# By-source record scatters taken out of the relational attention's loop and put behind gathers and into projections

**Trace summary.** The page is one execution under the profiler, slowest core; times in us unless marked ns, Lnnn a source line. Parts: engine busy times, 40 slices in busy tenths (PEclk is TensorE's granted clock), DMA queues, the critical chain, the costliest instruction groups (busy, mean ns, idle before and its releaser), DMA issues. The chain is left out here.

```text
span 9303.5 us, 124679 instructions
## 1 busy us (share of the span) xinstructions
PE 4702.2 (51%) x20884; PEld 3548.9 (38%) x20885; DVE 4089.5 (44%) x13679; ACT 1835.7 (20%) x5176; POOL 6350.7 (68%) x6566
## 2 busy tenths in 40 slices
PE   0000055654755656885565553555555565355554
PEld 0000044443644445434444432444444444244453
DVE  7785055554311114326666654222222221555554
ACT  0000000000100001215555552000000000355553
POOL 2777777776677775767666656777767777277771
PEclk9999987776877777997777776777777777655555
DMA  1001045555333343344333332333343334333333
GB/s 50 2 2 38 2 151 156 156 156 132 118 105 104 105 102 77 117 159 114 107 107 109 107 83 72 105 104 105 105 93 105 105 105 100 105 80 79 79 79 69
DMA packets 446907, 894.64 MB, mean 96 GB/s; under 512 B 148278, under 2 KB 265268, under 8 KB 439732
## 3 DMA queue, kind: packets, MB, share of 16 engines
q0 software_dynamic: 276352, 607.67, 25.6%
q1 hardware_dynamic: 170164, 282.83, 9.1%
HBM read 767.69 MB, written 108.83 MB: 94 GB/s over the span
## 5 line engine op out<-in xcount | busy, mean ns | idle before, releaser
L563 POOL DMA_INDIRECT g_rows<-h,g_idx x1664 | 1594.1, 958 | 547.2 <-issue 505.6
L621 PE MATMUL g_part<-g_rows,g_hot 128*128 128x257 f32 (+1 forms) x3328 | 1216.8, 544 | 867.5 <-DMA g_rows<-h,g_idx 860.8
L621 PEld LDWEIGHTS g_part<-g_rows,g_hot 128*128 128x128 f32 x3328 | 927.9, 286 | 1124.4 <-issue 918.2
L1075 POOL DMA_INDIRECT k_x<-l_rows,l1a_idx x832 | 825.6, 992 | 389.2 <-issue 221.7
L1075 POOL DMA_INDIRECT k_x<-l_rows,l3a_idx x832 | 800.9, 963 | 405.3 <-issue 231.6
L216 POOL DMA_INDIRECT rec_dst<-so_rec_ring,so_addr_ring x781 | 773.7, 991 | 385.6 <-issue 240.0
L563 POOL DMA_INDIRECT l2r_rows<-support,l2r_idx x832 | 788.7, 948 | 279.6 <-issue 252.8
L563 POOL DMA_INDIRECT l2d_rows<-support,l2d_idx x832 | 789.3, 949 | 260.9 <-issue 253.1
L1212 PE MATMUL l1a_part<-k_x,l1a_hot 128*128 128x264 f32 x1664 | 657.0, 519 | 545.6 <-DVEq L1408 393.1
L621 PE MATMUL l2d_part<-l2d_rows,l2d_hot 128*128 128x256 f32 x1664 | 617.6, 551 | 446.7 <-DMA l2d_rows<-support,l2d_idx 441.0
L621 PE MATMUL l2r_part<-l2r_rows,l2r_hot 128*128 128x256 f32 x1664 | 610.1, 546 | 451.3 <-DMA l2r_rows<-support,l2r_idx 448.5
(11 more groups left out here) (424 smaller groups left out, 8458.5 us busy)
## 6 DMA issues: line engine op xcount, KB each, us to landing
g_keyrow<-edge_keys SPq DMA_DIRECT2D x104, 512.0 KB, 4.1
l_rows<-l1p_out SPq DMA_DIRECT2D x49, 1056.0 KB
g_rows<-h,g_idx POOLq DMA_INDIRECT x1664, 2.8
l1a_local_row<-edge_locals SPq DMA_DIRECT2D x52, 512.0 KB
l3a_local_row<-edge_locals SPq DMA_DIRECT2D x52, 512.0 KB
k_x<-l_rows,l1a_idx POOLq DMA_INDIRECT x832
l2d_rows<-support,l2d_idx POOLq DMA_INDIRECT x832, 2.7
l2r_rows<-support,l2r_idx POOLq DMA_INDIRECT x832, 2.7
```

The lines of the kernel that those rows point to most:

```text
L563: pool.indirect_dma_start(out=rows[:, j, u, 0:width], out_offset=None, in_=table, in_offset=bass.IndirectOffsetOnAxis(ap=idx[:, j, u:u + 1 ...
L621: nc.tensor.matmul(flat(part[:, bass.ds(buckets[u] % RUNS, 1), 0:cols]), hot[:, j, u, :], rows[:, j, u, 0:cols], start=False, stop=True, s ...
L1075: pool.indirect_dma_start(out=rows[:, slot * GA + u, :], out_offset=None, in_=table, in_offset=bass.IndirectOffsetOnAxis(ap=idx[:, j, u:u ...
```

**Starting point.**

| | before |
|---|---|
| median of 3 runs | 9301.92 us |
| the profiled execution, its span | 9305.23 us, 9303.5 us |
| busy: PE / DVE / ACT / POOL | 4702.2 / 4089.5 / 1835.7 / 6350.7 us |
| DMA, mean over the span | 96 GB/s |
| 4500 to 5500 us (inside `l1a`): PE / DVE / ACT / POOL busy | 592.11 / 675.12 / 575.19 / 687.08 us |
| the same stretch: granted clock of TensorE, DMA share | 0.77, 0.41 |

**Task.**

```python
edge_index = jnp.stack([src, dst])
h = jnp.maximum(_layernorm(x, axis=-1), 0.0)
x = x + _L0_gnn_ref(h, ..., edge_index)                # two neighbour means with projections
h = jnp.maximum(_layernorm(x, axis=-1), 0.0)
x = x + _L1_gnn_ref(h, ..., edge_index, edge_type_8)   # attention, a table of rows for each of 8 relations
h = jnp.maximum(_layernorm(x, axis=-1), 0.0)
x = x + _L2_gnn_ref(h, edge_index, edge_type_11, ...)  # out[row] += w * support[col]; out[col] += w * support[row]
h = jnp.maximum(_layernorm(x, axis=-1), 0.0)
x = x + _L3_gnn_ref(h, src, dst, ...)                  # attention with 2 heads
```

**Patch.** The two scatters of each group leave the loop of `attention`, with the small loads of `todo` that fed them and SyncE's waits. Both `attention` and `gather_sum` now call `scatter_part`, which issues its sets after the last gather of the stage: 48 in `l1a`, 14 each in `g0` and `g1`, 76 in all. The other 28 of the 104 go to stages that had some already: 10 each to the projections `s0p` and `s1p`, 4 to `l1p`, 2 to `l2p` and 2 to `l1x`. The total stays at 782.

```diff
--- before.py
+++ after.py
@@ -43,8 +43,8 @@
 NEG = 1e30
 PIECES = 4
 OWN_PARTS = ((0, 2), (2, NI))
-SHARE = 2
-ASIDE = {"e0": 26, "s0p": 90, "s1p": 90, "l1x": 8, "l1f": 10, "n1": 32, "l1p": 300, "l1d": 38, "n2": 30, "l2p": 44, "l3f": 6, "l3w": 4}
+ASIDE = {"e0": 26, "s0p": 100, "s1p": 100, "l1x": 10, "l1f": 10, "n1": 32, "l1p": 304, "l1a": 48,
+         "l1d": 38, "n2": 30, "l2p": 46, "l3f": 6, "l3w": 4, "g0": 14, "g1": 14}
 BANKS = 2
 EMPTY = 64
 NEED = 256
@@ -526,6 +526,7 @@
         summed = box.sem("tiles_summed")
         emptied = box.sem("runs_emptied")
         got = box.sem("got")
+        bring_records, scatter = scatter_part(c, box, ASIDE.get(tag, 0))
         if unpacked:
             records = box.sb("records", [P, T // PIECES, 4], I32)
             piece_in, piece_out = box.sem("piece_in"), box.sem("piece_out")
@@ -533,6 +534,7 @@
 
             @block.sync
             def _(sp):
+                bring_records(sp)
                 for src, dst in load:
                     sp.dma_start(dst, src).then_inc(got, 16)
                 for q in range(PIECES if unpacked else 0):
@@ -563,6 +565,7 @@
                             pool.indirect_dma_start(
                                 out=rows[:, j, u, 0:width], out_offset=None, in_=table,
                                 in_offset=bass.IndirectOffsetOnAxis(ap=idx[:, j, u:u + 1], axis=0)).then_inc(landed[j], 16)
+                scatter(pool)
 
             @block.scalar
             def _(act):
@@ -973,7 +976,7 @@
     return g * (CYCLE // n) + j // n + 1
 
 
-def attention(nc, tag, c, order, index, table, width, H, R, floor, near, sums, room, ring, breaks_d, later=None, shift=0):
+def attention(nc, tag, c, order, index, table, width, H, R, floor, near, sums, room, ring, breaks_d, shift=0):
 
 
     D1 = width // H
@@ -990,7 +993,6 @@
         local_row = box.sb("local_row", [P, GA * P], BF16)
         breaks = [box.sb(f"breaks{h}", [TH, P]) for h in range(2)]
         idx = box.sb("idx", [P, CYCLE, GA], I32)
-        todo = box.sb("todo", [P, 2, SHARE, 5], I32) if later else None
         typed = box.sb("typed", [P, GA, R])
         picked = box.sb("picked", [P, GA, R, H])
         score = [box.sb(f"score{h}", [P, GA, H]) for h in range(2)]
@@ -1023,8 +1025,7 @@
         landed = [box.sem(f"landed{h}") for h in range(ring)]
         row_in = box.sem("row_in")
         breaks_in = [box.sem(f"breaks_in{h}") for h in range(2)]
-        fed = [box.sem(f"fed{h}") for h in range(2)]
-        scattered = [box.sem(f"scattered{h}") for h in range(2)]
+        bring_records, scatter = scatter_part(c, box, ASIDE.get(tag, 0))
         with nc.Block() as block:
 
             @block.sync
@@ -1036,8 +1037,6 @@
 
                 def bring(k, h):
                     sp.dma_start(breaks[h][:, :], breaks_d[bass.ds(k * TH, TH), :]).then_inc(breaks_in[h], 16)
-                    if later:
-                        sp.dma_start(todo[:, h, :, :], later[0][:, bass.ds(k * SHARE + later[2], SHARE), :]).then_inc(fed[h], 16)
 
                 sp.wait_ge(ready, 1)
                 sp.dma_start(sums[:, :, :], c.zeros[:, :].rearrange("p (o c) -> p o c", o=1)
@@ -1053,14 +1053,9 @@
                         bring_row(k + 3)
                     if comes(k + 2):
                         hold(sp, scanned, k + 2, held)
-                        if later:
-                            hold(sp, scattered[j % 2], turn_of(g, j, 2) * (16 * SHARE), held)
                         bring(k + 2, j % 2)
 
                 each_group(nc.sync, bring_ahead)
-                if later:
-                    for h in range(2):
-                        sp.wait_ge(scattered[h], 16 * SHARE * (NG // 2))
 
             @block.gpsimd
             def _(pool):
@@ -1075,14 +1070,9 @@
                         pool.indirect_dma_start(
                             out=rows[:, slot * GA + u, :], out_offset=None, in_=table,
                             in_offset=bass.IndirectOffsetOnAxis(ap=idx[:, j, u:u + 1], axis=0)).then_inc(landed[slot], 16)
-                    if later:
-                        hold(pool, fed[j % 2], turn_of(g, j, 2) * 16, held)
-                        for u in range(SHARE):
-                            pool.indirect_dma_start(
-                                out=later[1], out_offset=bass.IndirectOffsetOnAxis(ap=todo[:, j % 2, u, 4:5], axis=0),
-                                in_=todo[:, j % 2, u, 0:4], in_offset=None).then_inc(scattered[j % 2], 16)
 
                 each_group(nc.gpsimd, gather)
+                scatter(pool)
 
             @block.scalar
             def _(act):
@@ -1829,10 +1819,8 @@
                            scoreT[:, :, :].rearrange("p k (s r h) -> p k s r h", s=2, r=R8))
             normalize(nc, "n1", c, x, acc)
             relation_tables(nc, "l1p", c, acc, wT, scoreT, rows_d, near)
-        given = c.src_given
-        c.src_given += SHARE * NG
         attention(nc, "l1a", c, order, order.rel_other, rows_d.rearrange("n (r d) -> (n r) d", r=R8), D, H1, R8, True,
-                  near, sums, room, 3, c.breaks8_d, later=(c.todo_d, c.rec_src_d, given))
+                  near, sums, room, 3, c.breaks8_d)
         rden = box.sb("rden", [P, NB, H1])
 
         def divide(dve):
```

**Effect.** The kernel needs nearly the same time, 0.28% more.

| | before | after |
|---|---|---|
| median of 9 runs | 9301.63 us (9300.44 to 9305.2) | 9328.99 us (9323.3 to 9335.07) |
| ratio, 95% interval | | 1.0028 (1.0018 to 1.0038) |
| the profiled execution, its span | 9305.23 us, 9303.5 us | 9335.07 us, 9333.3 us |
| busy PE / DVE / ACT / POOL | 4702.2 / 4089.5 / 1835.7 / 6350.7 us | 4688.1 / 4085.4 / 1835.8 / 6340.8 us |

The kernel is 27.4 us slower. No engine is busy longer by more than 0.1 us, so the time is waiting.

A forecast was written before the change was run, and what follows sets the result against it. The prediction took the round trip between TensorE and DVE to pace the relational attention. Its terms, -5 + 3 + 0, about -2 us, gave 9300 us against 9301.92, 8 times in 10 between 9274 and 9313 us.

The forecast's parts named there:

- the reading: In the attention's loop: the TensorE-DVE round trip sets the pace, GpSimd waits 150.1 us for TensorE, so it mostly waits longer.
- The 5 us of gain: In the attention's stage: gain of 5 us for fewer small loads at its start and less traffic.
- with the last landing 1 to 3 us: End of g1: 18.9 us of scatters fit in 19.7 us; the last landing makes it 1 to 3 us too long.
- 3 us for the two neighbour sums together: Ends of g0 and g1: the 14 scatters behind each one's gathers cost 3 us in all.
- The 48 scatters behind the attention's gathers: End of the relational attention: 64.8 us of scatters meet 69.6 us and fit, at no cost.
- The 28 in projections cost 0 to 2 us: In the projections: 28 more scatters run beside TensorE's work and should cost 0 to 2 us.
- The way to slower: Three stage ends: scatters queue behind the last gathers' data, each some 10 us later, 9331 us; slower by over 0.2%: 0.10.

**Why the prediction was wrong.**

The main cause of the 27.4 us (9301.63 to 9328.99 us): GpSimd ends each stage with a drain, an instruction that holds the engine, and its length goes by the indirect DMAs behind it, 0.082 us each (up to 100 of them; in stages of 300 and more it took 6.0 to 9.2 us, with the same slope from a later start of the count). With scatters behind a stage's last gathers, or ten more of them in a projection, it no longer runs beside other work, but ends last, and all engines wait for it. In the second neighbour sum it took 6.42 us, from 3528.86 to 3535.28, when every other engine was done at 3528.80; in the second projection 8.21 us.

- **The loop: the reading was right, the size of its gain was not.** I had read that TensorE and DVE set its pace, since GpSimd waited 150.1 us there for TensorE. The wait grew to 299.8 us, the gathers took 1348.6 us instead of 1348.0. Put back on top of the change, 104 scatters left the total where it was within the measurement (ratio to the kernel before 1.0023 instead of 1.0028). The 5 us of gain that I counted for fewer small loads were nothing.
- **The step that failed: what stands between a stage's last scatter and its end.** I had "with the last landing 1 to 3 us", and so 3 us for the two neighbour sums together. From the last scatter's end to the drain's end it was 7.7 us in each: 1.3 us of landing and then 6.4 us of drain. The sums grew by 5.1 and 7.8 us, about 2 us of it from gathers that took 1 us longer in each. With these two tails alone added to the kernel before, it took 9313.20 against 9303.68 us.
- **The 48 scatters behind the attention's gathers** were to fit by 5 us, 64.8 against 69.6 us. They took 60.4 us (one starts 1.26 us after the other, not 1.35), but 1.3 us of landing and 9.2 us of drain followed. The drain ended 2.0 us after the last other engine, and the stage grew by 4.1 us; the other 2.1 us lie ahead of the drain, and no run has this tail alone.
- **"The 28 in projections cost 0 to 2 us"** failed by the same omission: I compared the issuing with TensorE's work and left out what follows it. Ten more sets in each of two projections cost 4.1 and 5.2 us, four in the relation tables 1.2 us. With the two projections' extra sets alone the kernel took 9318.85 against 9310.62 us on that run's chip.
- **The way to slower that I named had nearly the time, 9331 us, and the wrong mechanism.** Scatters queued behind the gathers' data were to end the three tails late. The last scatter landed 1.1 us after GpSimd was done with it, and with the wait for the landing taken out of the two sums the kernel still took 9328.02 us. A third of the loss lay in the projections, where that mechanism has no gathers to wait behind. It exists in small: in the second sum the first scatters landed from 3522.20 on, together with the last gathered rows (3522.31) and 11 us after their issue, but the fourteenth no longer. With 9 and 11 scatters behind the gathers instead of 14, the drain began 3.2 and 3.6 us after the last of them instead of 1.3.
- **What confirms the cause, and what stays open.** 19 of the 782 sets moved so that issuing, 1.3 us and the drain fit, with the loop still empty, gave 9310.52 us where the kernel before took 9303.68: 1.0008 (0.9998 to 1.0018) of the kernel before, where the change has 1.0028. Some 7 us, not separable from zero by that interval, were not recovered. The trace has the two neighbour sums 4.3 us longer, 2.7 us of it drains that still ended last; single traces differ by 1.6 to 3.2 us in stages that nobody changed. The two parts that were added alone cost 9.5 and 8.2 us, 17.7 of the 27.4; for the attention's tail and the relation tables there are only the 4.1 and 1.2 us of the trace, and the rest stays open.

The trace of before held the answer. Its drains behind 4 to 90 scatters lie on the same line (0.38 to 7.40 us), and behind its 38 scatters of the attention's division the next stage began 5.2 us after the last of them, with all other engines idle. That gap, against 2.4 us behind 4 scatters, was there to be seen in the timeline.

**What to carry to other kernels.**

When work is moved beside or behind other work on GpSimd, price the stage's end as well: last issue, landing, and a drain of 0.08 us for each indirect DMA since the last one (6 to 9 us here in stages of 300 and more). A stage has room only if all of that fits; ten scatters too many cost a projection 5 us here. A wait that the engine already has in a loop (150 us here) is room too, and 104 scatters placed there cost nothing that could be measured: taking it out buys nothing unless the engine ends last. Before filling gaps, read from a stage that already ends on the engine how long it takes from its last instruction to the next stage.

**What the runs showed of the hardware.**

- GpSimd's DRAIN at a block's end took 0.38 us behind 4 indirect DMAs, 3.16 behind 38, 7.40 behind 90 and 8.21 behind 100. The same instruction took 0.01 us on ScalarE. The Trainium skill, "VectorE: DVE Perf Modes", section "The DRAIN you can't avoid", gives about 12 ns, constant, on all five engines, for the drains that come from the runtime's preamble and postamble. ScalarE's in the barrier at a block's end is of that size; GpSimd's behind indirect DMAs is not, and no run shows whether the page means these drains too.
- A drain also waits for landings: in the midst of scatters it held GpSimd 3.0 to 4.0 us for ten of them while a projection's other engines worked (5.4 and 5.5 us the first time) and 2.0 us afterwards, where 0.87 us would follow from that line, and each time it ended 0.44 to 0.45 us after the last landing. The work for each DMA and that wait overlap: behind 846 DMAs with no wait for the landing ahead of it, the drain ended 6.4 us after the last scatter and 5.3 us after its landing.
- An indirect DMA's duration in the profile is not its data's: the last scatter of the second neighbour sum ends at 3527.54 and lands at 3528.68, and the kernel before issued that stage's last gather by 3498.75, while its last rows landed at 3511.25. The Trainium skill, "Perfetto Trace Analysis", section "DMA Instruction — SWDGE (GPSIMD)", says that the profiler's end for such a DMA is the end of descriptor generation and not of the data's movement; the trace agrees, with 1.1 and 12.5 us from the profiled end to the landing.
